# CIN tower: G from operands split into a rounded and a rest part, with x2 kept for one chunk only

**Profile.** How to read it: one execution, slowest core, us unless ns; L and a number is a source line. 1 busy time by engine, 2 the same in 40 slices (tenths; PEclk the granted TensorE clock), 3 DMA queues, 4 the chain that set the end, 5 groups by cost and what they waited for, 6 DMA issues and landing times.

```text
span 1137.4 us, 17481 instructions
## 1 busy us (share of the span) xinstructions
PE 1096.1 (96%) x4502; PEld 762.9 (67%) x4502; DVE 856.5 (75%) x1472; ACT 908.8 (80%) x3274; POOL 688.1 (60%) x612
## 2 busy tenths in 40 slices
PE   1899999999999999999999999999999999999999
PEld 0676666666767767676767767666666776666655
DVE  3597989897884778888887578888787577877750
ACT  1585798888986789898987689898888588889961
POOL 7888898886766357667583456858586331333230
DMA  6736433333435323433243432322343623312020
GB/s 224 202 87 156 114 87 77 87 77 85 114 96 150 82 72 77 104 77 86 76 123 91 137 86 77 86 78 75 86 122 78 168 56 86 91 32 73 1 112 0
DMA packets 53496, 107.81 MB, mean 95 GB/s; under 512 B 11505, under 2 KB 25201, under 8 KB 52498
## 3 DMA queue, kind: packets, MB, share of 16 engines
q1 hardware_dynamic: 36994, 87.71, 28.4%
q10 hardware_dynamic: 8208, 16.86, 4.7%
q0 software_dynamic: 8192, 2.11, 2.0%
HBM read 102.44 MB, written 4.20 MB: 94 GB/s over the span
## 4 chain that ended last, share of the span: by engine, by line
PE 76%; ACT 11%; issue 1%; DMA 1%; DVE 0%; ACTq 0%
PE acc L746 18%; PE y_act_ps L835 12%; PE y_act_ps L839 12%; PE y_act_ps L837 12%; ACT batch_sb L526 11%; PE y_dve_ps L835 5%; PE g_ps L807 4%; PE y_dve_ps L837 4%; PE y_dve_ps L839 4%; PE g_ps L790 3%; DMA w_sb<-in_w 1%; PE y_act_ps L868 1%; ACT g_sb L495 0%; PE acc L898 0%; PE y_dve_ps L898 0%
## 5 line engine op out<-in xcount | busy, mean ns | idle before, releaser
L526 ACT ACTIVATE batch_sb<-y_act_ps,x0t_sb 128x128 f32<-128x128 f32 x3072 | 821.7, 461 | 141.7 <-PE y_act_ps L839 132.4
L410 POOL TENSOR_TENSOR acc<-acc 128x768 f32<-128x768 f32 (+2 forms) x192 | 252.1, 1313 | 325.9 <-DVE acc L718 315.7
L692 DVE SCALAR_TENSOR_TENSOR batch_sb<-y_dve_ps,x0t_sb,batch_sb 128x128 f32<-128x128 f32 x1024 | 287.1, 342 | 194.8 <-PE y_dve_ps L839 194.6
L396 POOL DMA_INDIRECT xg<-in_table,rows_chunk x256 | 337.2, 1317 | 71.3 <-issue 64.0
L835 PE MATMUL y_act_ps<-w1h,x1h 128*128 128x512 f32 x768 | 350.4, 456 | 4.8 <-issue 1.9
L839 PE MATMUL y_act_ps<-w1h,x1l 128*128 128x512 f32 x768 | 301.4, 393 | 0.0
L837 PE MATMUL y_act_ps<-w1l,x1h 128*128 128x512 f32 x768 | 300.3, 391 | 0.0
L746 PE MATMUL acc<-z,w_sb 128*128 128x512 f32 x510 | 240.8, 592 | 3.1 <-DVE z L636 3.1
L718 DVE TENSOR_TENSOR acc<-acc,batch_sb 128x1536 f32<-128x1536 f32 x128 | 230.0, 1797 | 8.8 <-ACT batch_sb L526 1.0
L835 PEld LDWEIGHTS y_act_ps<-w1h,x1h 128*128 128x128 f32 x768 | 144.3, 188 | 78.5 <-ACT batch_sb L526 33.8
L837 PEld LDWEIGHTS y_act_ps<-w1l,x1h 128*128 128x128 f32 x768 | 144.8, 188 | 47.0 <-issue 23.9
(11 more groups left out here) (77 smaller groups left out, 595.1 us busy)
## 6 DMA issues: line engine op xcount, KB each, us to landing
xs<-x_scratch SPq DMA_DIRECT2D x256, 256.0 KB, 3.8
w_sb<-in_w ACTq DMA_DIRECT2D x52, 256.0 KB, 3.8
g_sb<-in_w SPq DMA_DIRECT2D x2, 2048.0 KB, 11.7
xg<-in_table,rows_chunk POOLq DMA_INDIRECT x256, 5.4
x_scratch<-xg SPq DMA_DIRECT2D x64, 64.0 KB
xi<-x_scratch SPq DMA_DIRECT2D x30, 128.0 KB, 2.7
xs<-x_scratch SPq DMA_DIRECT2D x30, 128.0 KB, 2.7
batch_sb<-in_w ACTq DMA_DIRECT2D x3, 1024.0 KB, 6.8
```

Of the source, the lines that this page charges most:

```text
L396: nc.gpsimd.indirect_dma_start(out=xg[:, s, j * DIM:(j + 1) * DIM], out_offset=None, in_=table, in_offset=bass.IndirectOffsetOnAxis(ap=row ...
L410: nc.gpsimd.tensor_tensor(acc[:, par, 0:width, :], acc[:, par, 0:width, :], acc[:, par, width:2 * width, :], ALU.add).then_inc(folded, 1)
L526: last = nc.scalar.activation(batch_sb[:, b, i, n * H:(n + 1) * H], y_act_ps[i][:, n * H:(n + 1) * H], ACT.Copy, scale=scale_of(par, q, f))
L692: last = nc.vector.scalar_tensor_tensor(out=slot, in0=y_dve_ps[j % 2][:, n * H:(n + 1) * H], scalar=scale_of(par, q, f), in1=slot, op0=ALU ...
```

**Starting point.**

- time, median of 3 (range): 1139.93 us (1137.85 to 1141.35)
- profiled execution, time: 1139.21 us
- its span: 1137.4 us
- granted TensorE clock: 1.0
- PE busy: 1096.1 us, 96%
- DVE busy: 856.5 us, 75%
- ACT busy: 908.8 us, 80%
- POOL busy: 688.1 us, 60%
- chain that ended last: PE 76%, ACT 11%

**Task.**

```python
def _L0_rec_ref(input, W0, b0, W1, b1, W2, b2):        # input (B, 64, 16)
    x_vec, outs = input, []
    for W, b in [(W0, b0), (W1, b1), (W2, b2)]:
        z = jnp.einsum('bhd,bfd->bhfd', x_vec, input)
        B, h, f, d = z.shape
        z = z.reshape(B, h * f, d)
        x_vec = jnp.einsum('oc,bcd->bod', W, z) + b[None, :, None]
        outs.append(x_vec.sum(axis=2))
    return jnp.concatenate(outs, axis=1)

e = jnp.stack([tbl_f[ids[:, f]] for f in range(64)], axis=1)
z = _L0_rec_ref(e, ...)
h = jnp.concatenate([z, dense_ctx], axis=1)
h = jnp.maximum(h @ W_top1 + b_top1, 0.0)
h = jnp.maximum(h @ W_top2 + b_top2, 0.0)
y = h @ W_top3
```

**Modification.** x2 and x0bd are each kept as a rounded part (h, in the one-pass float32r type) and a rest (l). G becomes x2h·x0bdh + x2h·x0bdl + x2l·x0bdh: six one-pass matmuls for a quarter, three for each half, in place of two four-pass ones. VectorE makes x0bdl by four more instructions for each quarter, and GpSimd makes x2h and x2l by two more. x2 has one buffer in place of two, and a fold waits for the G that read it last.

```diff
--- before.py
+++ after.py
@@ -62,7 +62,7 @@
 ADDS = 3
 FOLD_WIDTHS = (6, 3, 1)
-FOLD_STEPS = len(FOLD_WIDTHS) + 2
+FOLD_STEPS = len(FOLD_WIDTHS) + 4
 AHEAD = 3
 W2P = 16
 W2F = FIELDS // W2P
@@ -157,9 +157,11 @@
         x0t_sb = sb("x0t_sb", [P, 2, 2, P])
         batch_sb = sb("batch_sb", [P, PERQ, 3, NC])
         acc = sb("acc", [P, 2, 3 * UF, H])
-        x2t = sb("x2t", [P, 2, NQ, H])
+        x2h = sb("x2h", [P, NQ, H], F32R)
+        x2l = sb("x2l", [P, NQ, H], F32R)
         b1_sb = sb("b1_sb", [P, H])
-        x0bd = sb("x0bd", [P, 2, HB, GF])
+        x0bdh = sb("x0bdh", [P, 2, HB, GF], F32R)
+        x0bdl = sb("x0bdl", [P, 2, HB, GF], F32R)
         g_sb = sb("g_sb", [P, GF, GB])
         sums = sb("sums", [P, 3, BATCH])
         M1, M2 = TOP1 // P, TOP2 // P
@@ -246,6 +248,7 @@
         y_dve = sem("y_dve")
         added = sem("added")
         folded = sem("folded")
+        x0bdh_ready = sem("x0bdh_ready")
         x0bd_ready = sem("x0bd_ready")
         s2_ready = sem("s2_ready")
         x0bd_ones = sem("x0bd_ones")
@@ -400,9 +403,9 @@
                     if j in fold_after:
                         fold(fold_after[j])
-            def fold(g, c, q):
-
-                par, x2 = q % 2, c % 2
+            def fold(g, c, q, first=False):
+
+                par = q % 2
                 pool.wait_ge(added, at(g, c, ADDS * NQ, ADDS * (q + 1)))
                 for n, width in enumerate(FOLD_WIDTHS):
                     if n > 0:
@@ -414,13 +417,20 @@
                 nc.gpsimd.tensor_tensor(acc[:, par, 0, :], acc[:, par, 0, :], acc[:, par, 2, :], ALU.add)\
                     .then_inc(folded, 1)
                 pool.wait_ge(folded, at(g, c, FOLD_STEPS * NQ, FOLD_STEPS * q + n + 1))
-                nc.gpsimd.tensor_tensor(x2t[:, x2, q, :], acc[:, par, 0, :], b1_sb[:], ALU.add)\
+                nc.gpsimd.tensor_tensor(acc[:, par, 2, :], acc[:, par, 0, :], b1_sb[:], ALU.add)\
+                    .then_inc(folded, 1)
+                if not first:
+
+                    pool.wait_ge(g_done, at(g, c, NQ, q + 1 - NQ))
+                nc.gpsimd.tensor_tensor(x2h[:, q, :], acc[:, par, 0, :], b1_sb[:], ALU.add).then_inc(folded, 1)
+                pool.wait_ge(folded, at(g, c, FOLD_STEPS * NQ, FOLD_STEPS * q + n + 3))
+                nc.gpsimd.tensor_tensor(x2l[:, q, :], acc[:, par, 2, :], x2h[:, q, :].bitcast(F32), ALU.subtract)\
                     .then_inc(folded, 1)
             gather(0, 1, 0, first=True)
             gather(1, 2, 1)
             pool.wait_ge(b1_loaded, 16)
-            gather(2, 3, 2, fold_after={7: 0}, fold=lambda q: fold(0, 0, q))
+            gather(2, 3, 2, fold_after={7: 0}, fold=lambda q: fold(0, 0, q, first=True))
             def chunk(g, c, k):
                 if not (k is not None and k + AHEAD >= NCHUNK):
@@ -430,7 +440,7 @@
                         pool.wait_ge(x0_stored[s], 64 * g + 64 * ((c + AHEAD) // GC))
                     gather(GC * g + c + AHEAD, GC * g + c + AHEAD + 1, s,
                            fold_after={3: 1, 7: 2, 11: 3} if k == 0 else {3: 0, 7: 1, 11: 2, 15: 3},
-                           fold=lambda q: fold(g, c, q))
+                           fold=lambda q: fold(g, c, q, first=(k == 0)))
                 else:
                     for q in range(NQ):
                         fold(g, c, q)
@@ -583,7 +593,9 @@
             nc.vector.tensor_scalar(rows_sb[:], ids_sb, vmax, voff, ALU.min, ALU.add).then_inc(rows_ready, 1)
             for i in range(2):
-                nc.vector.tensor_copy(x0bd[:, i, :, FIELDS:GF], mask.unsqueeze(2)).then_inc(x0bd_ones, 1)
+                nc.vector.tensor_copy(x0bdh[:, i, :, FIELDS:GF], mask.unsqueeze(2)).then_inc(x0bd_ones, 1)
+                nc.vector.tensor_scalar(x0bdl[:, i, :, FIELDS:GF], mask.unsqueeze(2), 0.0, None, ALU.mult)\
+                    .then_inc(x0bd_ones, 1)
             dve.wait_ge(w0_loaded, 16)
             dve.wait_ge(w0b_loaded, 16)
@@ -664,10 +676,16 @@
                     dve.wait_ge(g_done, at(g, c, NQ, q - 1 - NQ))
                 col = q % 2 * FIELDS
+                x0 = x0t_sb[:, par, q // 2, col:col + FIELDS]
                 nc.vector.tensor_tensor(
-                    x0bd[:, q % 2, :, 0:FIELDS],
-                    x0t_sb[:, par, q // 2, col:col + FIELDS].unsqueeze(1).to_broadcast([P, HB, FIELDS]),
-                    mask.unsqueeze(2).to_broadcast([P, HB, FIELDS]), ALU.mult).then_inc(x0bd_ready, 1)
+                    x0bdh[:, q % 2, :, 0:FIELDS], x0.unsqueeze(1).to_broadcast([P, HB, FIELDS]),
+                    mask.unsqueeze(2).to_broadcast([P, HB, FIELDS]), ALU.mult).then_inc(x0bdh_ready, 1)
+                dve.wait_ge(x0bdh_ready, at(g, c, NQ, q + 1 - NQ))
+                for b in range(HB):
+                    last = nc.vector.scalar_tensor_tensor(
+                        out=x0bdl[:, q % 2, b, 0:FIELDS], in0=x0, scalar=mask[:, b:b + 1],
+                        in1=x0bdh[:, q % 2, b, 0:FIELDS].bitcast(F32), op0=ALU.mult, op1=ALU.subtract)
+                last.then_inc(x0bd_ready, 1)
             def chunk(g, c, k):
                 par = c % 2
@@ -765,7 +783,7 @@
                     .then_inc(x0t_done if m else x0t_half_done, 1)
             pe.wait_ge(const_loaded, 16)
-            pe.wait_ge(x0bd_ones, 2)
+            pe.wait_ge(x0bd_ones, 4)
             pe.wait_ge(gathered_first, 16 * HALF_GATHERS)
             nc.tensor.transpose(x0t_ps, xg[:, 0, 0:P], ident).then_inc(x0t_first_done, 1)
             for k in range(HALF_ITEMS):
@@ -776,7 +794,6 @@
             def make_g(g, c, q):
-                par = (c - 1) % 2
                 last = isinstance(g, int) and GC * g + c == NCHUNK
                 halves = g_last_halves[q % 2] if last else g_halves
                 pe.wait_ge(folded, at(g, c, FOLD_STEPS * NQ, FOLD_STEPS * (q + 1 - NQ)))
@@ -785,11 +802,12 @@
                 elif q > 0:
                     pe.wait_ge(g_ready, at(g, c, NQ, q - NQ - (1 if last else 0)))
                 pe.wait_ge(x0bd_ready, at(g, c, NQ, q + 1 - NQ))
-                for half in range(2):
-                    rows = slice(half * HP, (half + 1) * HP)
-                    mm = nc.tensor.matmul(halves[half], x2t[rows, par, q, :],
-                                          x0bd[rows, q % 2, :, :].rearrange("p b f -> p (b f)"),
-                                          start=True, stop=True)
+                for n, (x2, x0bd) in enumerate(((x2h, x0bdh), (x2h, x0bdl), (x2l, x0bdh))):
+                    for half in range(2):
+                        rows = slice(half * HP, (half + 1) * HP)
+                        mm = nc.tensor.matmul(halves[half], x2[rows, q, :],
+                                              x0bd[rows, q % 2, :, :].rearrange("p b f -> p (b f)"),
+                                              start=(n == 0), stop=(n == 2))
                 mm.then_inc(g_done, 1)
             def use_w2(g, p):
```

**Estimate beforehand.** The prediction took TensorE to bound the kernel where the change acts, and summed 1140 us, minus 8 saved in G, plus 4 for GpSimd's longer fold, to 1136 us, range 1125 to 1148.

**Effect.** Change in run time: +1.1%.

The kernel after takes 1155.53 us (median of 4, 1153.99 to 1159.96) against 1140.64 us in the same comparison: a ratio of 1.0107 with a 95% interval of 1.0064 to 1.015. It is slower by 15 us by the medians, and by about 12 us by this ratio. The profiled execution took 1159.96 us, the slowest of the four, with a span of 1158.1 us and a granted clock of 0.993; so what its trace shows lies some 4 us above the median.

The account below looks back on a forecast made before the run.

Parts of the forecast that it names:

- TensorE bounds, and three passes save 0.12 us a G.: In G on TensorE: three passes take 0.35 us in place of 0.47; times 60 G, minus 7 us.
- The extra 1 us hoped for from the change of mode: In G on TensorE: some of the 0.38 us around the passes may go too, so minus 8 in place of minus 7.
- The stretch read for it, 131 to 200 us: Read as the second chunk: TensorE busy 68.94 of 69 us, VectorE 62.42, GpSimd 61.81.
- VectorE's four small instructions fit its idle time later in the chunk.: On VectorE: four added instructions a G, guessed at 0.9 us, fit idle time later in the chunk; no term in the sum.
- GpSimd's longer fold makes it 10 us late once, and 4 us of that reach the end.: GpSimd, near 155 us: five folds, about 2 us each; VectorE and buffers absorb over half, plus 4 us once.
- The sum itself.: For the whole kernel: 1140 - 8 + 4 = 1136 us, with the tail hardly moving.
- The way named for a slower time: G on TensorE: six matmuls don't overlap, 0.7 us streaming for 0.47, plus 14 us; with GpSimd's delay 1156 us.

**Why the prediction of 1136 us was wrong.**

The main cause: VectorE hands TensorE the block-diagonal x0 of a chunk's first G too late. VectorE makes it directly behind an add that waits for GpSimd's fold, and the change lengthened both, the fold by two instructions and the x0 by four (x0bdl, its rest part). TensorE, which had been saturated, waited 12.1 us for it in the profiled execution: three times (chunks 3 to 5, 5.1 us in all) behind an add that waited 2.4 us for a late fold, and three times (chunks 2, 8 and 12, 7.0 us) without such a wait, because a fold that ran at the same time stretched VectorE's instructions ahead of it or x0bdl itself. Both additions are needed for it: the kernel after took 1155.53 us, 1139.38 us with VectorE's four instructions taken out, 1142.71 us with GpSimd's two taken out, and 1135.05 us with both taken out and the six one-pass matmuls kept. Moving only that x0 ahead of the add, with all work kept, took away every such wait and brought the kernel from 1.0107 to 1.0052 of the time before (1146.72 us).

- **"TensorE bounds, and three passes save 0.12 us a G."** Right. A G went from 0.85 to 0.75 us, its halves overlap, and the matmul part alone gives 1135.05 us, a gain of 5 us by the medians and of 2.6 us in the trace where 8 were forecast; the interval (0.9941 to 1.0018) does not exclude none. The extra 1 us hoped for from the change of mode did not come. The stretch read for it, 131 to 200 us, is not the second chunk but runs into the third, which starts at 177.2 us.
- **"VectorE's four small instructions fit its idle time later in the chunk."** This is the step that failed: a term put at nothing. The 0.9 us a G was about right (0.87 us undisturbed), but for the first G there is no "later": TensorE needs x0bdl at unit 14, right behind it. With these four as the only addition the kernel took 1142.71 us, 7.7 us more than without; on top of the long fold they cost 16 us (1155.53 against 1139.38). The busy share of VectorE (62.42 of 69 us) hid that one product in the chunk has a deadline.
- **"GpSimd's longer fold makes it 10 us late once, and 4 us of that reach the end."** Right alone, wrong in company. With the long fold alone the kernel took 1139.38 us, 4.3 us more than with neither, and the chain from 110 to 265 us was TensorE's. With both, GpSimd was the chain itself there, and TensorE was late by 5.0 us in the first units of chunk 2 (through x1l, which stands behind the same kind of add) and by 11.9 us at the start of chunk 6: it paid in each of chunks 2 to 5, not once.
- **The sum itself.** The terms were priced each against an otherwise unchanged kernel, and no term stood for what a fold and VectorE's instructions do to each other while they run side by side. Measured, the two additions cost 4.3 and 7.7 us alone and 20.5 us together, where the sum had 4, 0 and 4. The medians carry 0.3 to 0.4% each, so the surplus of 8.5 us is rough; the traces at the last unit show 2.3, 5.1 and 21.2 us, with the slowest execution as the last of these.
- **The way named for a slower time**, that six short matmuls with six weight loads don't overlap (1156 us), hit the number by chance: in the kernel after the halves of a G start 0.00 to 0.03 us apart, and with both additions taken out the same six matmuls took 1135.05 us.

What adds the surplus is only partly settled. Two parts are seen in the trace. First, GpSimd and VectorE stretch each other. Timeline of the kernel after, the second chunk (L685 makes x0bdl, L648 is VectorE's product for layer 1, L736 its add, L413 and L420 are instructions of GpSimd's fold):

```profile
132.09 3.73 DVE L685 SCALAR_TENSOR_TENSOR x0bdl<-x0t_sb,const_sb,x0bdh 128x64 fp32r<-128x64 f32 x4
...
132.55 3.58 POOL L413 TENSOR_TENSOR acc<-acc 128x768 f32<-128x768 f32 x3
...
136.75 3.56 POOL L420 TENSOR_TENSOR acc<-acc,b_sb 128x128 f32<-128x128 f32 x1
136.79 1.21 DVE L648 TENSOR_TENSOR z<-xi,xs 128x1024 f32<-128x1024 f32 x1
...
137.92 1.75 DVE L736 TENSOR_TENSOR acc<-acc,batch_sb 128x1536 f32<-128x1536 f32 x1
```

VectorE's four instructions, 0.87 us undisturbed, took 3.73 us while GpSimd folded, and an add of 0.46 us on GpSimd took 3.56 us while VectorE multiplied and added. The Trainium skill, page "SBUF — State Buffer", section "SBUF: two separate sides", says that VectorE, in a two-port mode or with two SBUF inputs, and GpSimd share a pair of ports, and that whichever instruction starts first holds it to its end. The trace agrees that one is held while the other runs at its usual length. The order of the starts doesn't show: in both cases the one that was held is recorded as the first to start (132.09 against 132.55 us, 136.75 against 136.79 us). With VectorE's four as the only addition, GpSimd was busy for 739.5 us in place of 690.9 us with neither, for the same instructions; 36 us of this are its gathers (374.9 in place of 338.7 us), and spans on GpSimd are rough. Second, TensorE's lower clock behind its two late stalls cost 2.5 and 1.65 us (5.29 and 4.45 us over a stretch that takes 2.80 us in the kernel before). How the surplus splits between waiting in series, stretching and clock was not isolated. The run in which the four instructions read one tensor operand in place of two (1151.84 us, ratio 1.0095) did not take the stretching away, and so could not price it.

That x2 has one buffer in place of two was not tested by a run of its own; in the trace it cost nothing that shows: the instruction that waits for the buffer, which writes x2h, has 0.0 us of idleness ahead of it in the kernel after.

**What to carry to other kernels.**

Before an addition on a busy but not saturated engine is called free, find the product on it that the saturated engine needs soonest, and what that product queues behind: a small instruction there can count in full where the same one elsewhere fits in the slack. Do not just add the prices of two additions on engines that wait for each other; take the longest path through both. When such a chain shows, reorder first: moving the product with a deadline ahead of the wait recovered about half of the loss without removing any work.

**What the runs showed of the hardware.**

- Two one-pass matmuls of 64 rows on the two halves of the array start 0.00 to 0.03 us apart, and such pairs follow each other at about 0.12 us for 260 columns in the short type, weight loads included (starts at 600.41 and 600.53 us); the first of a G takes longer (600.18 to 600.41 us).
- Behind idle gaps of 4.1 us (up to 117.7 us, start of the second chunk) and 2.7 us (up to 534.9 us) TensorE's granted clock fell to 1.2 GHz for some microseconds; passes that otherwise start 0.23 us apart then start 0.43 us apart. These stalls so cost more than their own length: the step of 5.5 us in chunk 8 is 2.7 us of waiting and some 2.9 us at the lower clock.
- VectorE instructions with one tensor operand in SBUF were stretched beside GpSimd as those with two were: the slowest of the 256 took 2.38 and 2.41 us, against medians of 0.25 and 0.28 us. The Trainium skill, page "SBUF — State Buffer", section "SBUF: two separate sides", gives two SBUF inputs or a two-port mode as the condition for VectorE to take the shared pair; which mode these instructions ran in, no trace here tells.
